# Products of constants in four waits of TensorE, in a decoder layer

### What is the reference?

```
x: 2 x 512 x 1024 f32, ctx: 2 x 1024 x 1024 f32
x = x + attention(layernorm(x))       # 32 query heads, 8 key/value heads of 128, causal,
                                      # keys and values through a low-rank latent (down, up)
x = x + fake_quant(layernorm(x)) @ fake_quant(ctx)      # 8 bit grid, per batch
h = layernorm(x)                      # mixture of 64 rank-8 experts
scores = (h @ Wq_w.T) @ keys.T        # router, 16 wide, then 64 experts
gate = softmax over the top 16 of scores, 0 elsewhere
z = (h @ A_w.T) as (64, 8) * gate
x = x + (z @ B_w.T) * 2
```

### What was edited?

Four times TensorE issues products of the constant tile `ones` with `ctx_sum` (128 x 128 by 128 x 512, f16), each into a PSUM bank whose next real product starts with `start=True`, so that nothing reads them: 14 at the program's start, 6 ahead of the wait for the first normalised tile of the last stage, 7 ahead of its router product, 10 ahead of the turn of its first gated tile. At the start `ctx_sum` holds the zeros of its clearing; later it holds the sums of the context.

```diff
+FIRST_FILL = 14
+TURN_FILL, ROUTER_FILL, GATE_FILL = 6, 7, 10
...
+            def fill(count, bank):
+
+                if bank == TURN_BANK:
+                    pe.wait_ge(x_qt_copied, 2)
+                if bank == X_BANK[0]:
+                    pe.wait_ge(x_added, 1)
+                for _ in range(count):
+                    nc.tensor.matmul(ps[:, bank, :], ones[:, :], ctx_sum[:, 0, 0:HALF], start=True, stop=True)
+
+            pe.wait_ge(consts, 4)
+            pe.wait_ge(ctx_summed, 1)
+            fill(FIRST_FILL, DOWN_BANK[3])
             pe.wait_ge(consts, 6)
...
                     t = i - 1
+                    if t == 0:
+                        fill(ROUTER_FILL, TURN_BANK)
                     pe.wait_ge(h3_lo, 2 * t + 2)
...
                 if 0 <= i < TT:
+                    if i == 0:
+                        fill(TURN_FILL, TURN_BANK)
                     pe.wait_ge(h3_done, i + 1)
...
                 if 0 <= i - 1 < TT - 1:
+                    if i == 1:
+                        fill(GATE_FILL, X_BANK[0])
                     turn_z(i - 1)
```

### What does the profiler show before the change?

How to read it: one execution, slowest core, us unless ns; L and a number is a source line. 1 busy time by engine, 2 the same in 40 slices (tenths; PEclk the granted TensorE clock), 3 DMA queues, 4 the chain that set the end, 5 groups by cost and what they waited for, 6 DMA issues and landing times.

```text
span 1114.9 us, 19887 instructions
## 1 busy us (share of the span) xinstructions
PE 1077.0 (97%) x6368; PEld 581.8 (52%) x6368; DVE 906.4 (81%) x1868; ACT 536.4 (48%) x1094; POOL 411.4 (37%) x423
## 2 busy tenths in 40 slices
PE   4999998999999999999999999999999999899998
PEld 3976544555555555555555555555555554445554
DVE  6789578988787878788888878788878898888864
ACT  4656366555444545454445445444545462333421
POOL 2049755544343435344343544343535242000000
PEclk9999999999999999999999999999999999989999
DMA  8017246654454455455545554454554489000001
GB/s 313 1 59 254 77 88 142 156 120 119 125 129 113 99 137 139 110 124 123 124 103 122 136 129 96 120 134 113 115 138 117 111 188 271 12 1 39 20 39 57
DMA packets 200865, 128.66 MB, mean 115 GB/s; under 512 B 171376, under 2 KB 173552, under 8 KB 199920
## 3 DMA queue, kind: packets, MB, share of 16 engines
q1 hardware_dynamic: 200816, 128.03, 44.7%
HBM read 68.23 MB, written 17.83 MB: 77 GB/s over the span
## 4 chain that ended last, share of the span: by engine, by line
PE 87%; DVE 7%; ACT 3%; issue 1%; DMA 1%; POOL 1%; SPq 0%; DVEq 0%; ACTq 0%; POOLq 0%
PE ps L1581 82%; PE ps L1832 2%; ACT prob L975 1%; DVE prob L1315 1%; DVE h_b L1106 1%; DVE wo_sb L1106 1%; PE ps L1884 1%; DMA o_t<-in_wdown 1%; PE ps L1595 1%; DVE prob_t L1106 1%; PE ps L1921 0%; PE ps L1867 0%; DVE wq_sb L1106 0%; DVE stats L1114 0%; DVE o_t L1106 0%
## 5 line engine op out<-in xcount | busy, mean ns | idle before, releaser
L712 POOL TENSOR_SCALAR prob<-prob,row_inv 128x128 f32<-128x128 f32 (+3 forms) x256 | 203.4, 813 | 437.8 <-DVE row_inv L1286 437.8
L1581 PE MATMUL ps<-wo_sb,o_t 128*128 128x512 f16 x1536 | 351.3, 379 | 3.6 <-DVE x_sb L1297 3.6
L1581 PE MATMUL ps<-h_b,wq_sb 128*128 128x512 f16 x1524 | 344.0, 382 | 0.0
L975 ACT ACTIVATE prob<-prob,neg_max 128x128 f32<-128x128 f32 (+3 forms) x256 | 140.6, 550 | 220.8 <-DVE neg_max L1321 220.8
L1581 PEld LDWEIGHTS ps<-h_b,wq_sb 128*128 128x128 f16 x1524 | 149.2, 98 | 179.8 <-issue 4.7
L1581 PEld LDWEIGHTS ps<-wo_sb,o_t 128*128 128x128 f16 x1536 | 147.3, 98 | 171.7 <-DVE x_sb L1297 6.3
L1297 DVE SCALAR_TENSOR_TENSOR x_sb<-ps,x_sb 128x512 f32<-128x512 f32 x256 | 174.2, 686 | 53.1 <-PE ps L1581 52.3
L1581 PE MATMUL ps<-prob_t,v_sb 128*128 128x128 f16 (+2 forms) x960 | 115.6, 273 | 6.9 <-DMA prob_t<-prob_s 6.9
L1581 PE MATMUL ps<-k_t,q_t 128*128 128x512 f16 (+3 forms) x768 | 114.8, 299 | 0.5 <-DVE neg_max L1321 0.5
L1315 DVE CUSTOM_DVE_ANT_0 prob<-ps,mask 128x512 f32<-128x512 f32 (+3 forms) x256 | 110.3, 484 | 2.3 <-issue 1.6
L1581 PEld LDWEIGHTS ps<-prob_t,v_sb 128*128 128x128 f16 x960 | 83.1, 98 | 36.6 <-DMA prob_t<-prob_s 7.7
(11 more groups left out here) (142 smaller groups left out, 1178.8 us busy)
## 6 DMA issues: line engine op xcount, KB each, us to landing
wq_in<-in_wq SPq DMA_DIRECT2D x64, 256.0 KB, 3.6
wo_in<-in_wo SPq DMA_DIRECT2D x32, 512.0 KB, 3.9
side_in<-in_ctx SPq DMA_DIRECT2D x16, 512.0 KB, 4.5
kv_parts<-wo_sb SPq DMA_DIRECT2D x7, 1024.0 KB, 5.2
x_sb<-in_x SPq DMA_DIRECT2D x8, 512.0 KB, 9.6
ctx_quantised<-side_out SPq DMA_DIRECT2D x16, 256.0 KB, 2.9
h_b<-ctx_quantised SPq DMA_DIRECT2D x2, 2048.0 KB, 10.8
out<-x_sb SPq DMA_DIRECT2D x8, 512.0 KB, 2.6
```

Source lines behind the costliest of these rows:

```text
L712: ins = nc.gpsimd.tensor_scalar(at, at, row_inv[:, u % 2, q:q + 1], S_P, ALU.mult, ALU.mult)
L975: ins = nc.scalar.activation(at, at, ACT.Exp, bias=neg_max[:, n % 2, q:q + 1], scale=SOFTMAX, accum_out=row_sum[:, n % 2, q:q + 1])
L1581: ins = nc.tensor.matmul(out_, lhs(i), rhs(j), start=start and n == 0, stop=stop and n == 3 * len(pairs) - 1)
```

### How fast was the old version?

| | |
|---|---|
| time, median of 3 (lowest to highest) | 1117.89 us (1117.43 to 1118.46) |
| profiled execution: time, span | 1116.66 us, 1114.9 us |
| busy: TensorE, VectorE, ScalarE, GpSimd | 97%, 81%, 48%, 37% of the span |
| granted TensorE clock, mean of the span | 0.994 |
| TensorE's first instruction | at 10.42 us |
| its next waits in the first stage | 1.75 us (until 15.82), 3.06 us (until 20.85) |
| its waits in the last stage's start | 1.35 us (until 972.92), 1.58 us (until 975.59), 2.41 us (until 989.05) |
| granted clock 970 to 975, to 980, to 985, to 990, to 995, to 1000 us | 0.98, 0.50, 0.84, 0.84, 0.82, 1.00 |

### Did it help?

Run time stayed within half a per cent, down by 0.16%.

| | before | after |
|---|---|---|
| median of 20 executions each (lowest to highest), us | 1118.18 (1115.99 to 1119.81) | 1116.58 (1115.02 to 1118.69) |
| ratio after to before, 95% interval | | 0.9984 (0.9978 to 0.9991) |
| profiled execution: time, span, us | 1116.66, 1114.9 | 1117.05, 1115.3 |
| busy TensorE, VectorE, us | 1077.0, 906.4 | 1081.6, 906.1 |

The change takes 0.16% off, 1.8 us by the ratio and between 1.0 and 2.5 us by its interval. The two profiled executions alone would say the opposite, 1115.3 us of span against 1114.9. The traces show why, and where the time went.

What follows compares the result with a forecast made beforehand. TensorE, busy 97% of the span, was taken as the limit nearly everywhere except in the two stages touched. Gains of 0.3 + 1.4 = 1.7 us gave 1116.2 us, between 1114.9 and 1117.9.

Steps and rivals of the forecast that it cites:

- The 13 fillers ahead of the first turn and the router product of the last stage: Last stage, 975 to 980 us: six and seven fillers save about 2.9 us, swallowed by TensorE's 2.41 us wait for VectorE.
- The start: First stage: faster transposes move VectorE's chain about 0.3 us, perhaps 0.4; faster products add nothing, as weights leave VectorE at 32.1 us.
- The clock behind the gated turn: Last stage, behind the 2.41 us wait: four transposes and sixteen products save 0.52 + 0.92 = 1.4 us; TensorE limits to the end.
- The sum of 1.7 us: Whole kernel: 0.3 us from the first stage plus 1.4 us behind the gated turn, giving 1116.2 us, a gain of 0.15%.
- The slower outcome: Gated turn: ten fillers at half clock take 4.3 us, not 2.2, delaying it 1.9 us; about 1119.5 us; chance of slower 0.06.

### Why was the prediction right, and where a step was off?

The main cause of the measured gain is the ten products ahead of the first gated turn: with them alone the kernel ran at 0.9982 of before (0.9973 to 0.9991), the whole change at 0.9984 (0.9978 to 0.9991). They kept TensorE's clock at 2.4 GHz behind a wait of 2.41 us for VectorE, where TensorE takes over as the engine that sets the time: from the gated turn to the next router product it was 4.04 us where it had been 5.38.

- **The 13 fillers ahead of the first turn and the router product of the last stage bring nothing.** The prediction held that the 2.9 us they save would be swallowed by VectorE's own chain. So it was: router and z products took 2.86 us less, the waits for VectorE grew by 2.70 us (a new one of 1.61 us, and 3.50 us in place of 2.41), and with these fillers alone the ratio was 1.000 (0.9991 to 1.001).
- **The start gives 0.3, perhaps 0.4 us**, through ScalarE's copy that waited for the transposes, and no more, since the third block of products needs weights from VectorE. Mechanism right, size a little low: 0.49 us, in all three profiles with these fillers (23.88, 23.87 and 23.88 us from the first transpose to those of the fifth tile, against 24.37 in all three without them). The forecast counted ScalarE's wait of 0.26 us for the transposes and not that its copy ahead of this one starts 0.24 us sooner too. About 0.2 us of it is lost behind waits for a DMA: TensorE was 0.58 us ahead of the trace before at 104 us and 0.39 us at 183 us, and 0.08 us of either is a first transpose that came sooner by itself. With these fillers alone the timing shows 1.000 (0.9991 to 1.001), so that no gain is measured there; it is read from the traces.
- **The clock behind the gated turn gives 1.4 us, and TensorE limits from there to the end.** The first half held, a saving of 1.34. The second half is the step that missed: TensorE does not limit all the way. TensorE now runs close enough to VectorE to wait 0.26 us for its addition into `x_sb` 20 us later, and only 0.90 us of the 1.34 is left in that pair of traces.
- **The sum of 1.7 us still came out, in part by luck, because of something that it left out.** The half clock behind the gated turn is not of one length. From the turn of the second quantised tile to the third tile's z product the kernels without the gate's fillers took 48.52, 48.85 and 50.06 us, those with them 47.62, 47.63 and 47.64. With the gate's fillers TensorE waits for VectorE in this stretch and its length hardly varies; the gain is 0.9, 1.2 or 2.4 us by the execution, 1.5 on the mean of these three, which is a rough figure. The single trace from which the forecast was made was the mildest of them. With 0.3 to 0.5 us from the start this agrees with the 1.8 us measured (1.0 to 2.5 by its interval).
- **The slower outcome**, fillers at the half clock that overrun the wait, was seen in part once, in the profile of the change with ten more fillers near 928 us: 3.16 us for the ten ahead of the gated turn, and a turn about 0.15 us late.

The two profiled executions differ the wrong way round, 1115.3 us after against 1114.9 before, because the clock fell behind another wait of 2.42 us near 928 us in the later one alone, for 1.69 us. It also fell there in two more kernels, one of them without any filler before 972 us, and it did not fall in the one profile with that wait filled.

### What carries over to other kernels?

Fill a wait of TensorE only where TensorE is the limit behind it: of four waits filled here one carried the gain, one gave half a microsecond in the traces and none that the timing could show, and two gave time that became waiting for VectorE. Check how far the next engine's chain is behind, because it caps the gain (0.90 us of 1.34 here). Where the clock may or may not fall behind a wait, one profile does not size the gain; compare the length of the same stage in several traces, and time enough executions.

### What did the runs show of the hardware?

A short wait is enough for the clock to fall, but not each time. Behind 2.41 to 2.42 us of idle time near 928 us the granted clock dropped to 1.2 GHz in three of five profiles and stayed at 2.4 in two. Behind a wait for a DMA near 171 us, 2.94 to 2.97 us long, it dropped in all six (the 15 products behind it took 2.17 to 3.38 us, where 15 of the same size took 1.81 us at full clock), and behind one near 183 us, 0.82 to 2.29 us long, in one of six. Behind the wait for the gated turn without fillers it dropped in all three, and the sixteen products took 4.54, 4.87 or 6.08 us against 3.62 at full clock. How much work ran at the half clock differed from trace to trace, and no run shows what sets it. The same holds for the rise: the 14 fillers at the start took 5.02, 4.49 and 5.38 us in three profiles. The Trainium skill, page "TensorE: Matmul & The Clock Gate", section "What's actually happening", says that what decides on the clock runs free of the kernel's start, so that the same kernel begins with varying numbers of slow products; these three durations agree.

Transposes follow the clock as products do: eight f32 transposes took 1.04 to 1.09 us at one level and 1.97 at the other.

The recorded clock cannot be trusted at the beginning: before the change it reads 1.00 from 0 to 28 us, while the first 16 transposes took 3.65 us against 2.14 behind fillers. There the durations tell the level, and the recorded clock does not.
